# Attention over 1024 tokens: the older half's products with V, in eight groups of one key block instead of four of two

## The edit

The older half's eight key blocks are given to slots 1 to 8, one each, in place of two each in slots 1, 3, 5 and 7. `parts` deals the blocks out evenly over the slots listed. The semaphore counts per pair stay as they are.

```diff
-PV_NEW_AT, PV_OLD_AT = (11, 12), (1, 3, 5, 7)
+PV_NEW_AT, PV_OLD_AT = (11, 12), (1, 2, 3, 4, 5, 6, 7, 8)
```

## What the kernel has to compute

```python
q = rope((xn @ q_w + q_b) by head); k = rope((xn @ k_w + k_b) by head)
v = (xn @ v_w + v_b) by head
scores = einsum('bhqd,bhkd->bhqk', q, k) / sqrt(64)     # causal mask
attn = softmax(scores)
ctx = einsum('bhqk,bhkd->bhqd', attn, v)
attn_out = ctx @ o_w + o_b + xn
```

## Baseline

| what | before |
|---|---|
| median of 3 runs | 2506.57 us (2506.34 to 2511.28) |
| the profiled execution | 2507.55 us, span 2505.6 us |
| TensorE busy | 2063.1 us, 82% |
| VectorE busy | 1666.8 us, 67% |
| ScalarE busy | 1440.3 us, 57% |
| GpSimd busy | 920.0 us, 37% |
| products with V (line 1341), TensorE busy | 290.4 us in 1536 instructions |

### One profiled run, no edit

The page is one execution under the profiler, slowest core; times in us unless marked ns, Lnnn a source line. Parts: engine busy times, 40 slices in busy tenths (PEclk is TensorE's granted clock), DMA queues, the critical chain, the costliest instruction groups (busy, mean ns, idle before and its releaser), DMA issues.

```text
span 2505.6 us, 41253 instructions
## 1 busy us (share of the span) xinstructions
PE 2063.1 (82%) x10326; PEld 1363.4 (54%) x10326; DVE 1666.8 (67%) x2947; ACT 1440.3 (57%) x2785; POOL 920.0 (37%) x797
## 2 busy tenths in 40 slices
PE   3749999879675999987966699996996669999698
PEld 1236666547324666655732466664662256666466
DVE  3957676669485666647948666674794766666488
ACT  2517676647542766655744366674674346766366
POOL 1544343223164434313315444341332453434222
PEclk9879999979796999997979799999897979999899
DMA  2000000001000000001100000000110000000011
GB/s 60 0 26 5 9 8 0 1 28 40 10 0 26 10 5 8 0 1 34 34 10 0 26 10 5 8 0 9 30 30 10 13 14 8 9 4 0 11 34 32
DMA packets 36210, 35.48 MB, mean 14 GB/s; under 512 B 3992, under 2 KB 30976, under 8 KB 36096
## 3 DMA queue, kind: packets, MB, share of 16 engines
q1 hardware_dynamic: 36096, 34.14, 4.7%
HBM read 32.03 MB, written 2.10 MB: 14 GB/s over the span
## 4 chain that ended last, share of the span: by engine, by line
PE 59%; DVE 20%; issue 10%; ACT 5%; POOL 4%; DVEq 1%; ACTq 0%; DMA 0%; POOLq 0%; SPq 0%
PE ps L1341 10%; PE ps L1180 7%; PE ps L1181 7%; PE ps L1182 7%; PE ps L1330 6%; DVE state L930 6%; PE ps L1320 4%; PE ps L1321 4%; PE ps L1356 3%; PE ps L1448 2%; PE ps L1208 2%; DVE q_split L993 2%; PE ps L1172 2%; DVE bx L923 2%; DVE ps L1008 1%
## 5 line engine op out<-in xcount | busy, mean ns | idle before, releaser
L707 ACT ACTIVATE probsT<-ps 128x512 f32<-128x512 f32 (+3 forms) x768 | 349.6, 493 | 382.4 <-PE ps L1330 381.7
L695 ACT ACTIVATE probs<-ps,least 128x640 f32<-128x640 f32 (+7 forms) x512 | 380.6, 743 | 65.4 <-DVE least L1003 59.5
L1330 PE MATMUL ps<-ident,probs 128*128 128x128 f32 x2304 | 349.4, 279 | 10.4 <-ACT probsT L707 10.2
L1320 PE MATMUL ps<-k_high,q_split 128*128 128x512 f32 (+3 forms) x768 | 309.2, 403 | 57.8 <-POOL k_low L550 38.6
L1330 PEld LDWEIGHTS ps<-ident,probs 128*128 128x128 f32 x2304 | 262.9, 141 | 128.2 <-issue 91.6
L538 POOL TENSOR_TENSOR roped<-turned 128x512 f32<-128x512 f32 x128 | 192.6, 1506 | 286.1 <-DVE turned L978 274.2
L1341 PE MATMUL ps<-probsT,vals 128*64 128x512 f32 (+3 forms) x1536 | 290.4, 502 | 5.2 <-ACT probsT L707 5.2
L1003 DVE CUSTOM_DVE_ANT_0 ps<-ps,row_masks 128x128 f32<-128x128 f32 (+3 forms) x256 | 127.6, 499 | 235.2 <-PE ps L1321 232.5
L1010 DVE TENSOR_REDUCE least<-ps 128x1 f32<-128x640 f32 (+3 forms) x256 | 262.3, 1025 | 9.1
L1321 PE MATMUL ps<-k_low,q_split 128*128 128x512 f32 (+3 forms) x768 | 259.0, 349 | 0.0
L755 ACT ACTIVATE hid<-ps,cols 128x512 f32<-128x512 f32 x256 | 176.4, 689 | 105.2 <-PE ps L1182 77.1
(11 more groups left out here) (213 smaller groups left out, 4252.2 us busy)
## 6 DMA issues: line engine op xcount, KB each, us to landing
w<-in_w SPq DMA_DIRECT2D x128, 128.0 KB, 2.0
w_pair<-in_w_pairs SPq DMA_DIRECT2D x36, 256.0 KB, 2.7
xin<-in_x SPq DMA_DIRECT2D x5, 512.0 KB, 3.9
out<-acc SPq DMA_DIRECT2D x4, 512.0 KB, 4.1
pos<-in_c_pos SPq DMA_DIRECT2D x1, 512.0 KB, 5.5
v_w<-in_v_w SPq DMA_DIRECT2D x1, 512.0 KB
o_w<-in_o_w SPq DMA_DIRECT2D x1, 512.0 KB
v_b<-in_v_b SPq DMA_DIRECT2D x1, 512.0 KB
```

Source lines behind the costliest of these rows:

```text
L695: act.activation(probs[:, t % 2, 0:width(t)], banks(2 * (t % 2))[:, 0:width(t)], ACT.Exp, bias=least[:, t:t + 1], scale=-1.0, accum_out=ro ...
L707: act.activation(dst, ps[:, T_BANK + g % 2, 0:k1 - k0], ACT.Copy).then_inc(t_taken, 1)
L1320: pe.matmul(o, q, k_high[par][h][:, k0:k1], start=True, stop=False)
L1330: made = pe.transpose(ps[:, T_BANK + g % 2, at - k0:at - k0 + P], probs[:, t % 2, at:at + P], ident[:, :])
```

## On the chip

The edit cost 0.7% of the run time.

The changed kernel took 2525.52 us (median of 4 runs, 2525.20 to 2525.67) against 2506.93 us of the kernel before (4 runs, 2506.34 to 2511.28): a ratio of 1.007, 95% interval 1.0053 to 1.0088, 18.6 us more. The forecast was 2508 us, range 2501 to 2514.

A forecast was written before the change was run, and what follows sets the result against it. TensorE was taken to bound the first half of a middle pair, so middle pairs add 0 us; last pairs add about 0.4 us each, 1.6 in four batches: 2506.6 + 1.6 = 2508.2 us, range 2501 to 2514.

The forecast's parts named there:

- no matmul is added, so a middle pair costs nothing more: Middle pairs: blocks 1, 3, 5, 7 move one slot later, no matmul added or removed, TensorE full: 0 us.
- TensorE was rightly seen as full there: First half of a middle pair: TensorE bounds it, busy 17.52 of 17.90 us at clock 1.00, and VectorE waits for it.
- a one-block group was taken as half of a two-block group: Old half's products in a middle pair: a block of 512 columns on two heads is half of 1.94 us, 0.97 us.
- evenly spread products win nothing: Middle pair: a gain would need stalls that spread products remove, and only 0.38 us of idle time shows.
- nothing is won there: Slot 7, ahead of unit 9's scores: loses less than half of 0.87 us, but VectorE is held by the 1.22 us q_split.
- The last pair of a batch: Block 3 moves behind the 3.91 us idle in slot 3: about 0.97 us more, partly given back, net about 0.4 us.
- the prediction's own way to a slower kernel: Last pairs: block 3 at a low clock after the idle time, nothing given back: 7.8 us in four batches, 2514.4 us.

## Review

### Why the prediction was wrong

- **The main cause of the slower kernel is the number of groups of half-width products.** The products with V have weights of 64 columns, two side by side, between full-width products and transposes of 128 columns. Each group of them, with the change from full width to half width and back, costs TensorE about 0.29 us. In the 24 middle pairs (six a batch, between its first and last) eight groups in place of four made the stretch from slot 1 to slot 9, up to slot 6 of which TensorE sets the pace, longer by 0.71 us each, 17 us. Two runs show it from both sides. With the eight groups in the odd slots alone, one block ahead of the transposes and one behind, that stretch grew by 1.18 us, 0.29 a group, and the kernel took 2534.53 us where the kernel before took 2509.49. With full-width weights (head 1's products left out) eight groups were not longer than four but 0.20 us shorter in the same stretch.
- **The whole does not add up from these 17 us alone.** In the changed kernel's trace the middle pairs grew by 17 us and the last pairs by 8.0, and 6.9 came back outside the pairs, most of it in one place where TensorE's clock stood at 0.50 for a shorter time. With eight groups in the middle pairs alone those grew by the same 17 us, but the kernel took only 9.9 us more (2516.96 against 2507.07 us), as 12.5 us came back in its trace. That the changed kernel ended at 18.6 us more, near the 17, is in part luck of the clock.
- **The step that failed: no matmul is added, so a middle pair costs nothing more.** The count of instructions is indeed unchanged, and TensorE was rightly seen as full there. But a one-block group was taken as half of a two-block group of 1.94 us, 0.97 us, with nothing for its borders. Measured are 1.01 us from its start to the next transpose, where two blocks have 1.87, and a gap of about 0.1 us ahead of it. The page before already had a sign: TensorE was busy there, and still the weight loads of the transposes stood idle for 91.6 us with no wait that the profile shows, about once behind each group (176 times); with eight groups it is 171.5 us in 281 times, 0.61 us each, and with eight full-width groups 70.7 us in 280, 0.25 us each.
- **That evenly spread products win nothing was not quite right either.** The prediction saw 0.38 us of idle time in a middle pair and gave it no gain. With full-width weights the spread took 0.20 us off the stretch, as TensorE's scores of the even slots waited less for exponentials. In the changed kernel, three more groups on TensorE's path at 0.29 us are 0.88, less 0.20 are 0.68, near the measured 0.71. The fourth lies in slot 8, behind the point where VectorE takes over. That nothing is won there, as VectorE is then held by its own work, was right: from its mask of unit 8's scores to slot 9's mark it took 8.34 us before and after.
- **The last pair of a batch: the mechanism was there, the size was not.** A block did move behind the wait for the next batch's norm, and was priced at 0.4 us net, at full clock. The stretch grew by 2.0 us in the mean. TensorE's granted clock was already 0.50 (1.2 GHz) when that wait of 5.29 us ended, and stayed there for 6.76 us of work; before, after a wait of 3.91 us, it fell about 0.7 us behind the wait's end, and 3.19 us of work ran at 0.50. The moved block took 1.98 us. The moved block is not the whole of it: with eight groups in the middle pairs alone and the last pair left as it was, the last pair's stretch grew by 1.2 us, with a wait of 3.92 us and a clock that was low at its end all the same. So the prediction's own way to a slower kernel, 7.8 us at a low clock with nothing given back, lies near the 8.0 us measured in part by luck. Nor is it what made the kernel slower: with eight groups in the last pairs alone the kernel took 2506.69 us, as before, as its pairs grew by 6.3 us in the trace and the three stretches between the batches' pairs shrank from 320.6 to 320.8 us each to 315.2 to 317.0.
- **The place of the groups counts for little in the middle pairs.** Four groups in the even slots made the middle stretch 0.16 us longer, not 0.71; that kernel's 2522.18 us come mostly from its last pairs, 2.85 us each, where two blocks stood behind the wait.
- **What stays open.** The full-width runs change the width and take away the side-by-side products at once. Whether a group's 0.15 us inside and 0.09 to 0.13 us ahead are the change of the array's mode alone or also the tail of two products side by side was not tried apart. Why the clock falls and rises at other moments when the pairs' length changes is not shown, and the times outside the pairs (6.9 us in the changed kernel's trace) are read from single traces.

The Trainium skill, page "TensorEngine Tiling (Array Packing)", section "Key Properties", says: "Changing tiling mode (not just tile) drains the TensorE". The traces fit this: the first product of a half-width group starts 0.32 to 0.36 us after the start of the last full-width one, where full-width products follow each other after 0.23; that a drain is the cause, no run shows by itself. The same section says that different tiles can load weights and multiply in parallel; here too the trace agrees, as four half-width instructions of 512 columns fit in 1.01 us and two full-width ones take 0.86.

### What to carry to other kernels

Where TensorE is full, count the changes between half-width and full-width weights as work: here 0.29 us there and back, a third of the 0.86 us that one block's products take. Keep side-by-side products together in few groups, and cut only full-width ones fine. Before moving work across a long wait of TensorE, read the granted clock on both sides of it, and judge such a move by the whole kernel in several runs: here 21.9 us more in the pairs became 9.9 us in the kernel, and 6.3 us became nothing.

### What the runs showed of the hardware that was not expected

- A group of half-width products costs about 0.29 us beyond its columns (1.18 us for four more groups; 0.59 us off a stretch whose two groups got full-width weights). Its weights are not loaded under the full-width product before it, and those of the transposes not under the group (0.81 us idle for "issue" at its end, 0.24 with full-width weights).
- The clock's low stretches make the time of one kernel wander by more than a change of several microseconds inside the pairs: with eight groups in the last pairs alone its runs went from 2495.88 us, at a mean granted clock of 0.922, to 2512.29 us, at 0.914.
- A key block takes 0.86 us of products either way: as one full-width product with one head's probabilities, or as two half-width ones side by side, each with its own head's.
